# A fused conv-attention and top-k feed-forward kernel: steps moved between ticks, and another order within TensorE's tick

## The diff under test

Steps move between ticks. The routing scores and their evacuation come a tick earlier, which takes them from even to odd ticks. The three exponentials of a tile, in one tick before, stand in ticks 8, 10 and 13 of the tile. The first two matmuls of `close` move a tick ahead as a step "early"; its "var" comes a tick later, as do the two "norm" steps at the opening. The difference steps of the keys come two ticks later on ScalarE and GpSimd, and one tick later in their DMA. The two bias matmuls of a convolution stand ahead of its first two taps. Within TensorE's tick the projection, output and chain steps stand directly behind the score tiles, ahead of the shifted tiles and weighted values. Semaphore `e_ready` is split into `ea_ready` and `er_ready`, and the waits follow.

```diff
         ATT = [(l, i) for _, l, i in sorted((T_IMG * i + START[l], l, i) for l in range(LAYERS) for i in range(B))]
         RANK = {li: a for a, li in enumerate(ATT)}
 
-        OPEN = {-55: ("mean", 0), -54: ("mean", 1), -52: ("var", 0), -45: ("norm", 0), -44: ("norm", 1),
+        OPEN = {-55: ("mean", 0), -54: ("mean", 1), -52: ("var", 0), -44: ("norm", 0), -43: ("norm", 1),
                 -38: ("cv1", 0), -36: ("cv1", 1)}
         CONV = {0: -28, 1: 61}
         QK_END = {0: -20, 1: 69}
...
-        CLOSE = {142: ("close", 0), 144: ("mean", 0), 146: ("var", 0),
-                 158: ("close", 1), 160: ("mean", 1), 162: ("var", 1)}
+        CLOSE = {141: ("early", 0), 142: ("close", 0), 144: ("mean", 0), 147: ("var", 0),
+                 157: ("early", 1), 158: ("close", 1), 160: ("mean", 1), 163: ("var", 1)}
...
         TURN_FIRST, SET_CONSTANTS, SET_POS, PREPARE_REST, TURN_REST, FOLD = -50, -50, (-33, -32), -27, -16, -15
 
         FFN_START, TILE_TICKS = 150, 8
-        SIMS, EVACUATE = {-4: 0, -2: 1}, {-3: 0, -1: 1}
+        SIMS, EVACUATE = {-5: 0, -3: 1}, {-4: 0, -2: 1}
         TOP, REPLACE, NEXT_TOP, CANDIDATES = 0, {1: 0, 2: 1}, 3, 4
-        TOP_C, REPLACE_C, NEXT_C, SELECT, EXPS, SUBTRACT, SUM, WEIGHTS, PRODUCT = 5, 6, 7, 12, 13, 14, 15, 16, 17
+        TOP_C, REPLACE_C, NEXT_C, EXPS_ALL, EXPS_TOP, SELECT, EXPS_REST, SUBTRACT, SUM, WEIGHTS, PRODUCT = 5, 6, 7, 8, 10, 12, 13, 14, 15, 16, 17
 
         FIRST_TICK, LAST_O = LOAD_X, 232
         END_TICK = T_IMG * (B - 1) + LAST_O
...
                           [(T_IMG * i + o, name, half, i, l) for l in range(LAYERS) for i in range(B)
                            for o, (name, half) in CHAIN[l].items() if name != "conv" or half == 5] +
                           [(T_IMG * i + o, name + ("2" if name != "close" else ""), half, i, None) for i in range(B)
-                           for o, (name, half) in CLOSE.items()])
+                           for o, (name, half) in CLOSE.items() if name != "early"])
         gen_steps = sorted([(T_IMG * i + START[l] + o, "rows", half, i, l) for l, i in ATT for o, half in ROWS.items()] +
                            [(T_IMG * i + START[l] + o, "project", half, i, l) for l, i in ATT
                             for o, (half, step) in PROJECT.items() if step == 2] +
...
                 act.activation(sim[:, t % 2, half * FH:(half + 1) * FH, :].rearrange("p h k -> p (h k)"),
                                PS[:, FFN, :], ACT.Copy).then_inc(sim_in, 1)
 
-            def weight_exps(i, t):
+            def exps_of_all(i, t):
                 tt = TILES * i + t
-                act.wait_ge(sel_ready, tt + 1)
+                act.wait_ge(cand_ready, tt + 1)
                 act.wait_ge(rstd2_ready, 2 * i + t // 4 + 1)
                 if tt >= 1:
                     act.wait_ge(w_ready, tt)
+                act.activation(e_all[:, :, :], cand[:, tt % 2, :, :], ACT.Exp,
+                               scale=rstd2[i % 2][:, t:t + 1]).then_inc(ea_ready, 1)
+
+            def exps_of_top(i, t):
+                tt = TILES * i + t
+                act.wait_ge(c16_ready, tt + 1)
+                if tt >= 1:
                     act.wait_ge(den_done, tt)
                 act.activation(e_top[:, :, :, :], top8[:, tt % 2, :, :, :], ACT.Exp,
                                scale=rstd2[i % 2][:, t:t + 1]).then_inc(et_ready, 1)
-                for to, of in ((e_all, cand[:, tt % 2, :, :]), (e_rest, candr2[:, :, :])):
-                    act.activation(to[:, :, :], of, ACT.Exp, scale=rstd2[i % 2][:, t:t + 1]).then_inc(e_ready, 1)
+
+            def exps_of_rest(i, t):
+                tt = TILES * i + t
+                act.wait_ge(sel_ready, tt + 1)
+                act.activation(e_rest[:, :, :], candr2[:, :, :], ACT.Exp,
+                               scale=rstd2[i % 2][:, t:t + 1]).then_inc(er_ready, 1)
 
             def output(i, step, half):
                 if step == "h":
...
                     for t, x_ in tiles(o):
                         if x_ in EVACUATE:
                             evacuate_sim(i, t, EVACUATE[x_])
-                        if x_ == EXPS:
-                            weight_exps(i, t)
+                        if x_ == EXPS_ALL:
+                            exps_of_all(i, t)
+                        if x_ == EXPS_TOP:
+                            exps_of_top(i, t)
+                        if x_ == EXPS_REST:
+                            exps_of_rest(i, t)
 
 
         @block.vector
...
                     if t == 3:
                         pe.wait_ge((shift0_in, shift1_in)[l], 32 * (i + 1))
                     y = Y0[i % 2] if l == 0 else Y1
+                    if t == 0:
+                        for part in range(2):
+                            pe.matmul(PS[HC * part:HC * part + HC, CH, :], conv_bias[:, l, :], ones3[:, :],
+                                      start=True, stop=False)
                     for part in range(2):
                         to = PS[HC * part:HC * part + HC, CH, :]
                         window = slice(16 * part + dy, 16 * part + dy + 16)
-                        if t == 0:
-                            pe.matmul(to, conv_bias[:, l, :], ones3[:, :], start=True, stop=False)
                         if t < 3:
                             pe.matmul(to, conv_rest[:, l, dy, :], y[0:HC, window, 2:2 + IMG], start=False, stop=False)
                         else:
...
                     last.then_inc(v_ready, 1)
 
             def close(i, step, half, g):
-                pe.wait_ge(*ch_before(g))
-                if step == "close":
+                if step != "close":
+                    pe.wait_ge(*ch_before(g))
+                if step == "early":
                     if half == 0:
                         pe.wait_ge(res_in, 32 * (i + 1))
                         pe.wait_ge(y_kept, i + 1)
-                    pe.wait_ge(y_ready, 2 * RANK[1, i] + half + 1)
                     pe.matmul(PS[:, CH, :], cv2_a[:, :], half_of(T_res, half), start=True, stop=False)
                     pe.matmul(PS[:, CH, :], cv2_b[:, :], half_of(y_res, half), start=False, stop=False)
+                elif step == "close":
+                    pe.wait_ge(y_ready, 2 * RANK[1, i] + half + 1)
                     pe.matmul(PS[:, CH, :], cv2_c[:, :], half_of(y_last, half), start=False, stop=True).then_inc(fin_ready, 1)
                 elif step == "mean":
                     pe.wait_ge(x2_ready, 2 * i + half + 1)
...
                 for i, o in images(g):
                     for l in range(LAYERS):
                         a, rel = RANK[l, i], o - START[l]
+                        if rel in ROWS:
+                            max_rows(a, ROWS[rel], g)
+                        if rel in PROJECT:
+                            project(l, a, *PROJECT[rel], g)
+                    if o in OUTPUT:
+                        output(i, *OUTPUT[o], g)
+                for i, o in images(g):
+                    if o in CLOSE:
+                        close(i, *CLOSE[o], g)
+                    if o in OPEN:
+                        open_(i, *OPEN[o], g)
+                    for l in range(LAYERS):
+                        if o in CHAIN[l]:
+                            chain(l, i, *CHAIN[l][o], g)
+                for i, o in images(g):
+                    for l in range(LAYERS):
+                        a, rel = RANK[l, i], o - START[l]
                         if weigh_at(rel) and not attend_at(rel):
                             weigh(l, a, *weigh_at(rel))
                         if attend_at(rel):
...
                             shifted(l, a, half, 4 * c + 2 * part + 1, g)
                             if weigh_at(rel):
                                 weigh(l, a, *weigh_at(rel))
-                for i, o in images(g):
-                    for l in range(LAYERS):
-                        a, rel = RANK[l, i], o - START[l]
-                        if rel in ROWS:
-                            max_rows(a, ROWS[rel], g)
-                        if rel in PROJECT:
-                            project(l, a, *PROJECT[rel], g)
-                    if o in OUTPUT:
-                        output(i, *OUTPUT[o], g)
-                for i, o in images(g):
-                    if o in CLOSE:
-                        close(i, *CLOSE[o], g)
-                    if o in OPEN:
-                        open_(i, *OPEN[o], g)
-                    for l in range(LAYERS):
-                        if o in CHAIN[l]:
-                            chain(l, i, *CHAIN[l][o], g)
                 for i, o in images(g):
                     for t, x_ in tiles(o):
                         if x_ in SIMS:
```

(36 more changed lines are left out.)

## What the kernel has to compute

```python
def bot_attention(x, qkv_w, rw, rh):        # 4 heads of 16, 1024 pixels
    q, k, v = (qkv[:, 0], qkv[:, 1], qkv[:, 2])
    logits = jnp.einsum('bhdi,bhdj->bhij', q, k + r) * HD ** (-0.5)
    a = jax.nn.softmax(logits, axis=-1)
    return jnp.einsum('bhij,bhdj->bhdi', a, v)
...
t = cbs(x, cv1_w, cv1_bn, 0)                # 1x1 convolution, norm, silu
ys = [t[:, :C], t[:, C:]]
for i in range(2):
    yi = ys[-1]
    z = bot_attention(cbs(yi, m_cv1_w[i], m_cv1_bn[i], 1), m_qkv_w[i], m_rw[i], m_rh[i])
    ys.append(yi + silu(bn_eval(conv2d(z, m_cv2_w[i], 0), m_cv2_bn[i])))
return cbs(jnp.concatenate(ys, axis=1), cv2_w, cv2_bn, 0)
...
sx, ix = jax.lax.top_k(sim[0], 16)          # feed-forward: 8 heads, 2 x 64 keys
sy, iy = jax.lax.top_k(sim[1], 16)
all_scores = sx[..., :, None] + sy[..., None, :]
scores, pk_idx = jax.lax.top_k(all_scores, 16)
h = softmax(scores) * gelu(einsum(x, down_embed[pk_idx]))
return einsum(h, up_embed[pk_idx])
...
x = x + conv_ref(ln_c(x))
t = t + ffn_ref(ln_t(t))
```

## Where the time went without the edit

| | |
|---|---|
| time, median of 3 runs (lowest to highest) | 1802.36 us (1797.09 to 1808.52) |
| profiled execution: its time, its span | 1809.12 us, 1807.3 us |
| busy: TensorE, VectorE, ScalarE, GpSimd | 1519.1, 1295.0, 1136.3, 636.7 us |
| busy from 555 to 1485 us: TensorE | 845.3 of 930 us |
| busy from 1485 to 1807 us: TensorE, VectorE | 192.4, 260.5 of 322 us |
| granted TensorE clock, mean | 0.885 |

### One profiled run, no edit

The page is one execution under the profiler, slowest core; times in us unless marked ns, Lnnn a source line. Parts: engine busy times, 40 slices in busy tenths (PEclk is TensorE's granted clock), DMA queues, the critical chain, the costliest instruction groups (busy, mean ns, idle before and its releaser), DMA issues. The chain is left out here.

```text
span 1807.3 us, 29870 instructions
## 1 busy us (share of the span) xinstructions
PE 1519.1 (84%) x6366; PEld 496.1 (27%) x6366; DVE 1295.0 (72%) x8682; ACT 1136.3 (63%) x2203; POOL 636.7 (35%) x1189
## 2 busy tenths in 40 slices
PE   6698899999998998999899988998989887878432
PEld 2321232233223332332223232332223222222110
DVE  3340243247788888887888887888888977888886
ACT  1265267676777777776877687768777864366221
POOL 4102112021435334532443344334243344333433
PEclk9578679899999999999999999999999998579655
DMA  2400440403040404030413041302221013000000
GB/s 65 78 19 24 79 65 22 87 23 62 22 88 29 63 16 99 29 62 8 81 55 45 25 82 50 49 25 48 56 45 28 4 51 49 6 25 7 7 1 12
DMA packets 50474, 76.41 MB, mean 42 GB/s; under 512 B 12565, under 2 KB 22393, under 8 KB 50297
## 3 DMA queue, kind: packets, MB, share of 16 engines
q1 hardware_dynamic: 48152, 74.50, 20.3%
q10 hardware_dynamic: 2144, 0.01, 0.1%
HBM read 45.64 MB, written 24.12 MB: 39 GB/s over the span
## 5 line engine op out<-in xcount | busy, mean ns | idle before, releaser
L741 ACT ACTIVATE P<-PS 128x512 f32<-128x512 f32 x1024 | 556.6, 602 | 65.4 <-PE PS L1235 62.5
L1023 DVE CUSTOM_DVE_ANT_0 above<-PS,above 128x512 f32<-128x512 f32 x512 | 355.0, 693 | 303.9 <-ACT above L749 290.7
L749 ACT ACTIVATE above<-PS 128x512 f32<-128x512 f32 x512 | 307.7, 601 | 282.5 <-PE PS L1206 278.8
L1235 PE MATMUL PS<-Qs,Ks 98*128 98x512 bf16 x1024 | 320.4, 393 | 54.5 <-DVE mx L1023 36.4
L1246 PE MATMUL PS<-P,vt 128*32 128x512 f32 x2048 | 290.1, 640 | 2.9 <-ACT P L741 2.7
L1206 PE MATMUL PS<-Kd,Qs 96*128 96x512 bf16 x512 | 214.1, 418 | 42.2 <-ACT above L749 31.0
L1212 PE MATMUL PS<-Ks,Qs 96*128 96x512 bf16 x512 | 211.4, 413 | 25.5 <-ACT P L741 21.4
L1176 PE MATMUL PS<-sim_w,TC 128*128 128x512 f32 x256 | 162.1, 719 | 68.1 <-ACT sim L702 67.6
L948 DVE MATCH_REPLACE8 simr<-srt,sim 128x64 f32<-128x64 f32 x1024 | 201.9, 227 | 0.0
L1235 PEld LDWEIGHTS PS<-Qs,Ks 98*128 98x128 bf16 x1024 | 90.7, 99 | 228.7 <-issue 82.9
L511 POOL TENSOR_TENSOR shf<-srt 128x256 f32<-128x256 f32 x64 | 39.2, 613 | 316.7 <-DVE srt L954 316.7
(11 more groups left out here) (173 smaller groups left out, 2081.5 us busy)
## 6 DMA issues: line engine op xcount, KB each, us to landing
part_scratch<-parts SPq DMA_DIRECT2D x48, 256.0 KB, 2.0
Qs<-part_scratch SPq DMA_DIRECT2D x96, 128.0 KB, 5.0
Ks<-part_scratch SPq DMA_DIRECT2D x96, 128.0 KB, 6.0
Kd<-difference_scratch SPq DMA_DIRECT2D x96, 64.0 KB, 7.9
Y<-Y SPq DMA_DIRECT2D x32, 136.0 KB, 2.4
X<-in_x SPq DMA_DIRECT2D x16, 256.0 KB, 7.3
t_scratch<-F SPq DMA_DIRECT2D x8, 512.0 KB, 3.2
T_res<-t_scratch SPq DMA_DIRECT2D x8, 512.0 KB, 3.8
```

Of the source, the lines that this page charges most:

```text
L741: act.activation(P[:, done % 2, h, :], PS[:, SECOND if h % 2 else TURN[1 - part], :], ACT.Exp, scale=float(HD) ** -0.5).then_inc(p_ready, 1)
L749: act.activation(above[pair % 2][:, :], PS[:, DIF, :], ACT.Relu).then_inc(above_ready, 1)
L1023: dve.tensor_tensor_reduce(out=above[pair % 2][:, :], in0=PS[:, TURN[n % 2], :], in1=above[pair % 2][:, :], scale=1.0, scalar=LEAST, op0=A ...
L1235: pe.matmul(PS[:, SECOND if n % 2 else TURN[1 - n // 2 % 2], :], Ks[l][:, h, 128 * c:128 * c + 128], half_of(Qs[l][:, h, :], half), start= ...
```

## A guess before measuring

TensorE was taken to bound the stretch where attention and top-k of several images overlap, VectorE the end. From 1802 us, 27 us came off for the overlap and 5 us for the end, giving 1770 us, range 1720 to 1828 us.

## Measured

Change in run time: +1.8%.

| | before | after |
|---|---|---|
| time, median (lowest to highest) | 1799.72 us (1791.37 to 1808.52) | 1831.28 us (1825.07 to 1837.81) |
| ratio to before, 95% interval | | 1.0175 (1.0113 to 1.0237) |
| profiled execution: its time, its span | 1809.12 us, 1807.3 us | 1837.81 us, 1836.0 us |
| granted TensorE clock, mean | 0.885 | 0.865 |
| TensorE busy, 555 to 1485 us | 845.3 us | 828.2 us |

The kernel is slower by 1.1 to 2.4%.

The account below looks back on a forecast made before the run.

Parts of the forecast that it names:

- the steps in front of the shifted tiles: In TensorE's tick: they cover the rest of the wait for row maxima, no longer cover the exponentials; counted as nothing.
- the gain of the evened ticks: Routing scores moved to odd ticks fill TensorE's holes: 27 us over the overlap; split exponentials: 5 us at the end.
- 27 us where the stages overlap: Half of 49 us from 80 filled places, 23 us between 555 and 1485 us, taken over the 1085 us of overlap.
- 5 us at the end: Where VectorE bounds, split exponentials ease ScalarE's 67.8 us wait for a selection; most is slack, so 5 us.
- The hole that was named: Odd ticks with little TensorE work, 0.19 and 0.42 us idle per tick pair; routing scores would fill it with 1.10 us.
- the sum of 46 us: TensorE's idle time, 555 to 1485 us: 30.7 us ahead of shifted tiles, 15.3 us ahead of the second score tile.
- The way to slower: Late exponentials delay odd ticks' second score tile 0.2 us, 36 us overall, no hole closed: 1838 us; slower by over 1%: 0.18.

## Looking back

### Why the prediction was wrong

Forecast were 1770 us (1720 to 1828) and a faster kernel; measured were 1831.28 us, slower by 1.75%. The change was two changes that work against each other, and the forecast mis-sized one and left the other out.

**What failed first: nothing was counted for the steps in front of the shifted tiles.** The forecast said that projection, output and chain steps in front of the shifted tiles cover the wait for the row maxima but no longer the exponentials, and took the two as equal. They are not. With the old order put back and all else kept, the kernel took 1715.69 us: the new order alone costs 116 us and is the main cause of the measured time. On the kernel before, the order alone took the time from 1807.37 to 1984.03 us. The wait for the maxima did shrink, from 30.7 to 8.6 us between 555 and 1485 us, so the cover that was foreseen is there; the rest was not.

How the order costs: TensorE has just computed score tiles, and ScalarE and VectorE work on them in its shadow. With the steps in front, the shifted tiles come late, ScalarE stands before the exponentials (236 us in those 930 us; 29 us with the old order), and then has exponentials and the next positive part to do one behind the other when TensorE needs both. The steps in front also wait themselves, with the shifted tiles behind them in TensorE's queue. Put between the shifted tiles and the weighted values, the same steps cost nothing that shows (1719.4 us). Only the place in front of the shifted tiles is dear.

How it becomes 116 us: compare four image periods (64 ticks each, tick 192 to 448) of the new and the old order, both with evened ticks. They last 805.57 and 720.96 us, 84.6 us apart. TensorE's idle time (length less busy) is 87.7 and 54.0 us: 33.6 us of it. Its busy time, for the same 3145 matmul records, is 717.91 and 666.92 us: 51.0 us. Nearly all of that is the clock: by its records it stands at 1.2 GHz for 34.1 and 8.5 us a period, in four periods 102 us more, of which TensorE was busy for 99 us, and half of that is 49 us. So 60% of the loss stands as a slower TensorE, and only 40% as waiting that a view of waits can show. That gaps bring the clock down was shown by filling some of them with matmuls that nobody reads: the time at 1.2 GHz fell to 16.0 us a period, and the kernel took 1795.64 us instead of 1831.28 us. Four stretches of the kernel after show one such place (window and length; busy us and records of TensorE, its weight loads, VectorE, ScalarE, GpSimd; granted TensorE clock; share of the DMA engines; GB/s):

```profile
1060.00:1085.30 25.30, 20.91 (x100) 7.11 (x100) 18.94 (x119) 19.31 (x36) 10.38 (x16) 1.00 0.08 28
1085.30:1092.10 6.80, 6.18 (x21) 1.57 (x22) 5.41 (x41) 4.23 (x10) 3.26 (x8) 0.50 0.11 41
1092.10:1102.30 10.20, 8.19 (x38) 2.22 (x36) 7.29 (x58) 9.16 (x20) 5.68 (x11) 1.00 0.44 76
1102.30:1115.90 13.60, 13.11 (x44) 4.98 (x45) 9.45 (x70) 7.53 (x16) 2.74 (x5) 0.50 0.96 142
```

The timeline ahead of these two falls shows what TensorE did: it stood 4.24 us behind ScalarE's two table loads, and later 0.52 and 1.34 us within five.

```profile
1081.09 1.28 ACT L732 ACT_TABLE_LOAD   x1
...
1083.45 1.28 ACT L712 ACT_TABLE_LOAD   x1
...
1085.91 0.61 PE L1222 MATMUL PS<-Kd,Qs 96*128 96x512 bf16 x1 [4.24 <-ACT above L761]
...
1096.49 1.10 PE L1192 MATMUL PS<-sim_w,TC 128*128 128x512 f32 x2 [0.52 <-ACT sim L703]
...
1101.33 0.59 PE L1251 MATMUL PS<-Qs,Ks 98*128 98x512 bf16 x2 [1.34 <-DVE mx L1039]
```

The Trainium skill, page "TensorE: Matmul & The Clock Gate", section "A second HAM failure mode: psum-queue depth-cycling", tells of a kernel that cycles through PSUM banks, whose short idle times between groups of matmuls came often enough to swing the clock between its two levels, and sets it apart from a swing that waits for DMA drive. The trace agrees with the swinging: 0.50 after gaps of 0.52 and 1.34 us.

A period has five such falls. Each begins within 3 us of a wait's end: 1.8 us ahead of the turned reciprocals, 1.3 us ahead of the opening's variances, the 4.24 us (this fall is there with the old order too) and the 1.34 us shown, and 1.8 us ahead of the convolution's first taps. One such gap alone does not decide it: with the old order a wait of 1.34 us for the row maxima stands in each period too (at 840.1 us of that kernel, for one), and no fall follows it.

**What was mis-sized: the gain of the evened ticks.** The forecast counted 27 us where the stages overlap and 5 us at the end, 32 us. With the old order the moves between ticks gave about 92 us (1715.69 against 1807.37 us, ratio 0.9514). By the starts of the score tile pairs' positive parts in the two profiled executions it is 26.6 us up to tick 192, 64.7 us in the six periods from there to the last pair, and 10.3 us at the end. The hole that was named did close: the waits of shifted tiles and second score matmuls, the sum of 46 us between 555 and 1485 us, came to 29 us, 17 us less where 23 us was forecast. But the gain was priced from idle time alone, and most of it was not idle time. In the four periods TensorE's idle time fell by only 8.4 us of the 34.1 us gained; 25.7 us came out of its busy time, with the same 3145 records. At most 5 us of that is the clock (half of four times 11.1 less 8.5 us).

Some 10 us comes from a move for which the forecast has no term: the two bias matmuls of a convolution now stand ahead of its first two taps. Before, bias and tap alternated, and the second half's tap began after the first half's had ended; now the taps of both halves run at the same time, as later taps, with no bias between them, did before (at 647.81 us). TensorE before and after (biases and first taps of one convolution; before, one later step too):

```profile
642.18 0.40 PE L1288 MATMUL PS<-ones,conv_bias 3*64 3x512 bf16 x1
642.50 1.07 PE L1290 MATMUL PS<-Y,conv_rest 64*64 64x512 f32 x2
643.50 0.40 PE L1288 MATMUL PS<-ones,conv_bias 3*64 3x512 bf16 x1
643.83 1.07 PE L1290 MATMUL PS<-Y,conv_rest 64*64 64x512 f32 x2
...
647.81 1.07 PE L1290 MATMUL PS<-Y,conv_rest 64*64 64x512 f32 x4
```

```profile
644.09 0.40 PE L1302 MATMUL PS<-ones,conv_bias 3*64 3x512 bf16 x2 [0.51 <-DVE veps L1097]
644.42 1.07 PE L1308 MATMUL PS<-Y,conv_rest 64*64 64x512 f32 x4
```

A tap stands as two records for each half. The first step takes 1.34 us instead of 2.65 us, and eight of them fall into the four periods. All sixteen make some 21 us, an estimate of this move's part in the 92 us.

For the last 10 us or so of the busy time there is only an argument: a score matmul stands as 0.39 us busy (at 1026.23 us of the kernel after), yet the next one starts 0.23 us after it did, where nothing is waited for; so short waits can hide in modelled ends. No run took one of the moves by itself.

**The way to slower came out by number, not by its steps.** 1838 us was named for the case that exponentials start late and no hole closes, at 31 us more wait ahead of the second score matmul. 1831 us was measured, but that wait grew by 6.6 us, and the holes did close. The first score matmul's wait for ScalarE grew more, from 13.9 to 32.5 us, but it is 30.6 us with the old order too, so the order did not make it. Only with the order alone, on uneven ticks, does it come near the named path: 44.4 us against 15.3 us, and then the loss is 177 us.

**What stays open.** Why the order's cost isn't the sum of its parts: with only the steps of old inputs in front (the convolution's later taps, the values, the early matmuls of `close`) the kernel took 1726.54 us, with only the others 1781.6 us, with both 1831.28 us, over 1715.69 us with none. A period of the profiled executions is longer by 2.4, 13.4 and 21.1 us than with none. TensorE's idle time nearly adds up (1.1, 6.6 and 8.4 us of that); its busy time does not (1.3, 6.8 and 12.8 us), as the time at 1.2 GHz goes from 8.5 to 11.1, 23.0 and 34.1 us. Why the clock falls so much more often with both was not shown. Of the 8.4 us, 4.7 stand ahead of the two score matmuls and 3.1 ahead of the turned reciprocals, the convolution's first taps and the opening's variances: late exponentials and the steps' own waits both play a part.

### What to carry to other kernels

When several engines go around a loop tile by tile, issue first what the other engines wait for, and keep the steps that nobody needs soon behind it; here the same steps cost 116 us in front of the shifted tiles and nothing that shows behind them. A change in two parts is forecast in two parts, each with its own sum: here one gave 92 us and the other took 116 us. And idle time on the bounding engine is not the whole price of a stall: here the gaps on TensorE came with a lower clock, which cost more than the gaps, so read the granted clock of the stretch beside the waits. Nor is it the most that can be gained: two matmuls that run at the same time save busy time, so look at which neighbours in the order do.

### What the runs showed of the hardware

TensorE with 60.1 us more matmuls, none of them useful, finished the kernel some 36 us earlier, as its half clock fell from 34.1 to 16.0 us of an image's period.

Two f32 matmuls with weights of 64 by 64, for the two halves of a bank's partitions, took 1.07 us together when one was issued right after the other, and 1.07 us each, one after the other, when a bias matmul stood between them.

With the new order the images fell into step: four periods in a row lasted 201.4 us each, with the falls of the clock at the same places of each, 28, 42, 148, 165 and 192 us after its start.
